# Issue order at the phase boundaries of a macaron block: fills, stores, gathers, and the slot at which units enter

**Trace summary.** One profiled execution on the slowest core, in us unless ns is written; L12 is line 12 of the kernel. 1 busy time (PEld: TensorE's weight loads), 2 busy tenths in 40 slices (PEclk: granted clock), 3 DMA queues, 4 the chain that ended last, 5 costly groups with the idle time before them and its releaser, 6 DMA issues.

```text
span 570.9 us, 11722 instructions
## 1 busy us (share of the span) xinstructions
PE 433.2 (76%) x3259; PEld 409.1 (72%) x3259; DVE 228.6 (40%) x976; ACT 220.9 (39%) x565; POOL 302.1 (53%) x363
## 2 busy tenths in 40 slices
PE   3407399998388798899859889889993969867850
PEld 3406299998388798889859779888982958767750
DVE  7690711111012487655441258866451112121216
ACT  4205044443133466554313346665641323333310
POOL 5687677300005787155750587716674167777730
PEclk9999999999878999998987999999997889999985
DMA  8983477665456653243735565214454565565607
GB/s 209 278 257 100 134 245 229 204 197 171 124 172 193 187 174 93 62 132 117 220 117 190 180 210 154 85 62 149 155 185 127 181 195 165 166 191 165 201 23 217
DMA packets 95753, 94.36 MB, mean 165 GB/s; under 512 B 13090, under 2 KB 68424, under 8 KB 95692
## 3 DMA queue, kind: packets, MB, share of 16 engines
q1 hardware_dynamic: 87278, 76.57, 43.2%
q0 software_dynamic: 8416, 17.06, 10.3%
HBM read 28.12 MB, written 25.03 MB: 93 GB/s over the span
## 4 chain that ended last, share of the span: by engine, by line
PE 39%; POOL 25%; issue 12%; DMA 10%; DVE 7%; SPq 4%; ACT 2%; DVEq 0%; POOLq 0%
POOL y_units L462 13%; PE bank L738 12%; PE bank L729 12%; POOL slot_rows L413 6%; POOL expert_rows_by_token L470 4%; DMA xg<-slot_rows 3%; PE bank L653 3%; DMA y_units<-expert_rows,result_i 2%; DVE X L1094 2%; PE bank L722 2%; PE bank L642 1%; PE bank L816 1%; POOL rs_a L448 1%; PE bank L760 1%; DMA expert_rows<-yt 1%
## 5 line engine op out<-in xcount | busy, mean ns | idle before, releaser
L738 PE MATMUL bank<-W2s,hT 128*128 x1248 | 177.3, 287 | 30.2 <-DVE yt L1074 27.2
L738 PEld LDWEIGHTS bank<-W2s,hT 128*128 128x128 f32 x1248 | 161.3, 201 | 37.3 <-issue 35.9
L729 PE MATMUL bank<-xT,w1t 128*128 128x128 f32 x1248 | 177.6, 289 | 0.0
L729 PEld LDWEIGHTS bank<-xT,w1t 128*128 128x128 f32 x1248 | 164.4, 205 | 0.0
L462 POOL DMA_INDIRECT y_units<-expert_rows,result_i x96 | 93.5, 974 | 124.2 <-DMA expert_rows<-yt 69.4
L413 POOL DMA_INDIRECT slot_rows<-XN,slot_i x128 | 126.7, 990 | 51.1 <-issue 36.6
L1074 DVE TENSOR_TENSOR yt<-bank,b_all 128x128 f32<-128x128 f32 x156 | 45.5, 291 | 241.4 <-PE bank L738 226.2
L548 ACT ACTIVATE hT<-bank 128x512 f32<-128x512 f32 x156 | 93.2, 597 | 105.1 <-PE bank L729 103.9
L543 ACT ACTIVATE xT<-bank 128x128 f32<-128x128 f32 x156 | 43.4, 278 | 161.3 <-PE bank L722 157.8
L722 PE MATMUL bank<-ident,xg 128*128 128x128 f32 x156 | 45.8, 294 | 33.7 <-DMA xg<-slot_rows 30.0
L1094 DVE SCALAR_TENSOR_TENSOR X<-y_units,gate,X 128x128 f32<-128x128 f32 x128 | 39.3, 348 | 44.4 <-DMA y_units<-expert_rows,result_i 37.2
(11 more groups left out here) (147 smaller groups left out, 416.2 us busy)
## 6 DMA issues: line engine op xcount, KB each, us to landing
w1t<-W1s SPq DMA_DIRECT2D x156, 256.0 KB
xg<-slot_rows SPq DMA_DIRECT2D x156, 66.0 KB, 1.9
expert_rows<-yt SPq DMA_DIRECT2D x117, 64.0 KB
slot_rows<-fill SPq DMA_DIRECT2D x32, 66.0 KB, 1.9
X<-in_L_attn_x_dram SPq DMA_DIRECT2D x8, 256.0 KB, 4.4
y_units<-in_L_ffn_W_dram SPq DMA_DIRECT2D x2, 1024.0 KB
slot_rows<-XN,slot_i POOLq DMA_INDIRECT x128, 3.8
out_dram<-X SPq DMA_DIRECT2D x16, 128.0 KB
```

Of the source, the lines that this page charges most:

```text
L729: last = M.matmul(bank[1 + n % 2][:, c * P:(c + 1) * P], w1t[:, n % WB, c * P:(c + 1) * P], xT[:, n % 2, :], start=True, stop=True)
L738: last = M.matmul(o, hT[:, n % 2, c * P:(c + 1) * P], w[:, bass.ds(e * F + c * D, D)], start=(c == 0), stop=(c == FC - 1))
```

**Starting point.**

- median of 3 runs: 570.59 us (569.34 to 572.47)
- profiled execution, its time / its span: 574.01 us / 570.9 us
- TensorE (PE) busy: 433.2 us (76%)
- GpSimd (POOL) busy: 302.1 us (53%)
- VectorE (DVE), ScalarE (ACT) busy: 228.6 us (40%), 220.9 us (39%)
- mean granted TensorE clock: 0.939
- chain that ended last, by engine: PE 39%, POOL 25%, issue 12%, DMA 10%, DVE 7%, SyncE's queue 4%

**Reference program.**

```python
def _L0_ffn_ref(x, router_w, router_b, W1, b1, W2, b2):
    logits = jnp.einsum('bsd,de->bse', x, router_w) + router_b
    topk_scores, topk_idx = jax.lax.top_k(logits, TOP_K)
    topk_gates = jax.nn.softmax(topk_scores, axis=-1)
    ...
    def expert_step(acc, params):
        w1, bb1, w2, bb2, c = params
        h = jax.nn.relu(jnp.einsum('bsd,df->bsf', x, w1) + bb1)
        y = jnp.einsum('bsf,fd->bsd', h, w2) + bb2
        return (acc + y * c[..., None], None)
...
x = x + 0.5 * _L0_ffn_ref(_layernorm(x), ...)
x = x + _L0_attn_ref(_layernorm(x), ...)   # q, k = elu + 1; per head context = k^T v; out = q context / (q . sum k)
x = x + 0.5 * _L0_ffn_ref(_layernorm(x), ...)
```

**Modification.** Spare-tile fills are issued apart from the region-end fills; those of phase 1 move into phase 0's loop (after tiles 8 and 12), the spare fills of phases 1 to 3 too (after tiles 16, 18, 20). The region-end fills of phases 2 and 3 stay at the phase's start, without the spare fill. There, stores of all results but the last three are issued ahead of the waits, the last three behind the first three loads; the register loads of a phase's first rows and experts stand before the waits on fills and scatters. TensorE waits for the first table only before phase 0, and for each later one at the unit that uses the bank. AFTER is 7 instead of 9. In phase 3 four token tiles (8 gathers) are gathered ahead of the first scatter, the others one token tile per three result tiles instead of two, the combines come every six result tiles instead of four, and the outputs' stores are issued within the loop.

```diff
+    FINAL, OUT_AT, EARLY = 6, 16, 4
-    AFTER = 9
+    AFTER = 7
 @@ sync
-            def fill_ends(phase):
-
-                if phase == 0:
-                    sp.wait_ge(s_dvc, 1)
-                    sp.wait_ge(s_const, 1)
-                sp.wait_ge(s_end, phase + 1)
-                for e in range(0, E, 4):
-                    for row in rows_of(sp, ends, phase, e, e + 4):
-                        sp.dma_start(xs[phase][bass.ds(row, P), :], fill[:, :]).then_inc(s_fill[phase], 16)
+            def fill_spare(phase):
+
                 sp.dma_start(xs[phase][DUMP:ROWS, :].rearrange("(t p) d -> p t d", p=P),
                              fill[:, :].unsqueeze(1).to_broadcast([P, SPARE, DW])).then_inc(s_fill[phase], 16)
+
+            def fill_ends(phase, experts):
+
+                for row in rows_of(sp, ends, phase, experts.start, experts.stop):
+                    sp.dma_start(xs[phase][bass.ds(row, P), :], fill[:, :]).then_inc(s_fill[phase], 16)
...
-            in_rows = []
-            for n in range(TILES + STORE_LAG):
-                if n < TILES:
-                    phase, k = n // SH, n % SH
-                    if k == 0:
-                        fill_ends(phase)
-                        sp.wait_ge(s_row, phase + 1)
-                        sp.wait_ge(s_eid, phase + 1)
-                        if phase == 0:
-                            sp.wait_ge(s_wc, 2)
-                        sp.wait_ge(s_fill[phase], 16 * (E + 1))
-                        sp.wait_ge(s_disp[phase], 16 * TH * K)
-                    if k % 4 == 0:
-                        in_rows = list(rows_of(sp, row0, phase, k, min(k + 4, SH)))
-                        experts = list(experts_of(sp, n))
-                    load(n, in_rows[k % 4])
-                    copy_w1(n, experts[k % 4])
-                m = n - STORE_LAG
-                if 0 <= m < 3 * SH:
-                    store(m)
-            for u in range(HU):
+            QUARTERS = [slice(e, e + 4) for e in range(0, E, 4)]
+            sp.wait_ge(s_dvc, 1)
+            sp.wait_ge(s_const, 1)
+            fill_spare(0)
+            sp.wait_ge(s_end, 1)
+            for q in QUARTERS:
+                fill_ends(0, q)
+            stored = 0
+            for n in range(TILES):
+                phase, k = n // SH, n % SH
+                if k == 0:
+                    if phase >= 2:
+                        sp.wait_ge(s_end, phase + 1)
+                        for q in QUARTERS:
+                            fill_ends(phase, q)
+                        while stored < n - 3:
+                            store(stored)
+                            stored += 1
+                    sp.wait_ge(s_row, phase + 1)
+                    sp.wait_ge(s_eid, phase + 1)
+                if k % 4 == 0:
+                    in_rows = list(rows_of(sp, row0, phase, k, min(k + 4, SH)))
+                    experts = list(experts_of(sp, n))
+                if k == 0:
+                    if phase == 0:
+                        sp.wait_ge(s_wc, 2)
+                    sp.wait_ge(s_fill[phase], 16 * (E + 1))
+                    sp.wait_ge(s_disp[phase], 16 * TH * K)
+                load(n, in_rows[k % 4])
+                copy_w1(n, experts[k % 4])
+
+                if phase >= 2 and k < 3:
+                    store(stored)
+                    stored += 1
+                while stored < min(n - STORE_LAG + 1, 3 * SH):
+                    store(stored)
+                    stored += 1
+
+                if n in (8, 12):
+                    if n == 8:
+                        sp.wait_ge(s_end, 2)
+                    fill_ends(1, QUARTERS[(n - 8) // 4])
+                if n in (16, 18, 20):
+                    fill_spare(n // 2 - 7)
+                u = (n - 3 * SH - OUT_AT) // FINAL
+                if n >= 3 * SH + OUT_AT and (n - 3 * SH - OUT_AT) % FINAL == 0 and u < HU:
+                    store_out(u)
+                    out_stored = u + 1
+            for u in range(out_stored, HU):
                 store_out(u)
 @@ gpsimd
+                for j in range(EARLY):
+                    if s == TILE_SLOT[3 * SH] + j:
+                        gather(1, j // PT, j % PT)
                 for n in tile_at(s, 4):
-                    if n >= 3 * SH:
+                    m = n - 3 * SH
+                    if m >= 0:
                         scatter_y(n)
-                        m = n - 3 * SH - 1
-                        if m >= 0 and m % 2 == 0 and m // 2 < TH:
-                            gather(1, m // 2 // PT, m // 2 % PT)
+                        j = EARLY + (m - 1) * PT // FINAL
+                        if m >= 1 and (m - 1) * PT % FINAL == 0 and j < TH:
+                            gather(1, j // PT, j % PT)
 @@ tensor
-            pe.wait_ge(s_row, 2)
+            pe.wait_ge(s_row, 1)
...
-                if u == HU:
-                    pe.wait_ge(s_row, 3)
+                if u % HU == 0:
+                    pe.wait_ge(s_row, u // HU + 2)
 @@ vector
-                    m = n - 3 * SH - 4
-                    if m >= 0 and m % 4 == 0 and m // 4 < HU:
-                        combine_gathered(1, m // 4)
+                    m = n - 3 * SH
+                    if m >= 4 and (m == 4 or m % FINAL == 0) and m // FINAL < HU:
+                        combine_gathered(1, m // FINAL)
+                        combined = m // FINAL + 1
+            for u in range(combined, HU):
+                combine_gathered(1, u)
```

**Outcome.** Change in run time: -3.2%.

The kernel takes 552.75 us (median of 4 runs, 552.64 to 555.03) against 571.53 us before (4 runs in the same measurement): ratio 0.9684, 95% interval 0.9642 to 0.9727. The forecast was 543 us.

The account below looks back on a forecast made before the run. Three engines limit in turn: TensorE in tiles, GpSimd in gathers and scatters, SyncE's in-order queue. Gains 8 (fills) + 1 (TensorE's start) + 4 (register loads) + 2 + 5 (slot) + 7 (last phase) = 27 us, about 543; 8 in 10 between 527 and 557.

Parts of the forecast that it names:

- Two terms of the sum: Fills moved into phase 0, 8 us net; units entering two slots earlier, 2 us in phase 1 and 5 in phase 2.
- The last phase: Phase 3: stores ahead of loads start GpSimd's gathers some 8 us sooner, holding SyncE costs about 1; net 7 us.
- save little more: Phase 3: later combines, no longer right behind their gathers, add little to the some 8 us from the earlier start.
- The fills: Between phases 0 and 1: fills issued inside phase 0 close some 14 us, SyncE's issue time takes 6 back; net 8.
- The slot: Units entering two slots earlier bring last scatters forward up to 5 us per phase; credited 2 in phase 1, 5 in phase 2.
- The scatters as the limit of phase 2's start: Before phases 2 and 3 the scatters end last; 2 us pass from the last landing, near 296.6, to the first load.
- holding SyncE for the last results: Last phase: holding SyncE for the last two results of phase 2 costs about 1 us.
- Register loads: Before phases 2 and 3: register loads leave the stretch between last scatter and first load, 2 us each time, 4 in all.
- TensorE's start: Start of the kernel: TensorE starts earlier, needing rows of table 0 only; 1 us.

**Why the prediction was right, and where its sum was not.**

The direction, and that the time would lie between 527 and 557 us, were right: 543 us was forecast, a gain of 27, and 552.75 us was measured, a gain of 18.8 against 571.53 us. Two terms of the sum, 15 us together, were worth nothing that the runs resolve, and one was too small. That the time lay in the range owes something to luck: the last phase gave 4 us more than forecast, and part of the rest of the gain can't be assigned to any one edit.

**Main cause.** The measured gain has its largest part in the last phase, 11.2 us of the 19.9 between the two profiled spans, and it needs two things together: the stores issued ahead, so that the last phase's gathers can start, and an order in which GpSimd never waits for VectorE. From its first tile to the end the last phase took 129.8 us before and 118.6 after; with only the old order put back, which leaves the early stores without it, it took 128.2, and with only the late stores put back 126.4. With the stores alone put back to eight tiles behind the loads the kernel took 560.56 us; with the last phase's order alone put back it took 559.18 us; with the moved fills and the slot both put back it took 552.77 us, as the whole change does. GpSimd's 71 indirect transfers (gathers and scatters) there stand 1.3 us apart (90.8 us for 70 steps in the kernel after; 102.8 us before, from 450.22 to 553.01), and their last one sets the end: with the stores put back they took 90.7 us as well, began 7.4 us later, and the span was 6.7 us longer. The change makes them no fewer; it begins them earlier and keeps them without gaps: the first gather comes 11.2 us behind the phase's first load instead of 20.0, and combines no longer wait for gathers issued just ahead of them (4.8 us in one wait instead of 28.6 us in eight). The outputs' stores within the loop gave nothing here: from the last scatter to the end it is 18.5 us, 17.9 before. The profile's chain names TensorE for most of this stretch after the change, because the result that a scatter near the end needs (523.04 to 523.34) is ready just when GpSimd gets to it (523.38, after the usual 0.30 us idle): the two engines are now about equally the limit, so that more speed in one of them alone should give little; no run tried it.

The Trainium skill, Perfetto Trace Analysis, section "GPSIMD Engine Instruction", advises to time GpSimd instructions by the spacing of their starts and not by the reported duration. The trace agrees that this matters: in the last phase after the change, durations of 0.94 to 1.13 us stand on starts 1.24 to 1.43 us apart, and only the spacing gives the stretch.

**The last phase: mechanism right, size wrong (7 us forecast, 11.2 measured).** The forecast had GpSimd as the limit and about 8 us from the earlier start; the first gather comes 8.8 us sooner behind the phase's first load. It failed where it took GpSimd to be nearly never idle once started, so that later combines would "save little more": before the change the 71 transfers took 12 us longer than without gaps, and with the order alone put back they still begin early (440.49 us) but take 10 us longer, and the kernel is 6.4 us slower. VectorE handles combines and tile results in one stream, so a combine that waits for a gather holds the result that the next scatter needs.

**The fills: 8 us forecast, nothing measured that the runs resolve.** The fills, which write the unused rows of a phase's slot table, moved from the starts of the phases into phase 0. The forecast had 14 us from the gap that this closes, and gave 6 back for the time that SyncE needs in phase 0 to issue them. The first was too large and the second too small: with only the fills put back, TensorE's wait ahead of phase 1 was 8.97 us instead of 2.32, phase 0, first tile to last, took 79.9 us instead of 87.0, phase 1 began at 156.99 us instead of 157.39, and the kernel took 550.52 us. So the move closed 6.7 us and cost 7.1. In phase 0 SyncE issues load, W1 copy, store and register loads only just ahead of TensorE, so time added there is TensorE's. SyncE's stream in the kernel after, with four fills between a store and the next load, and then without:

```profile
77.53 0.59 SPq L321 DMA_DIRECT2D expert_rows<-yt  x1
78.93 1.91 SPq L305 DMA_DIRECT2D slot_rows<-fill  x4
81.02 0.35 SPq L312 DMA_DIRECT2D xg<-slot_rows  x1
...
82.07 0.59 SPq L321 DMA_DIRECT2D expert_rows<-yt  x1
82.84 0.34 SPq L312 DMA_DIRECT2D xg<-slot_rows  x1
```

From the end of the store to the load it is 2.90 us instead of 0.18. Over the five places where fills were put in (2.90, 2.87, 0.69, 0.82 and 0.68 us) the excess is 7.1 us, as much as the fills lengthened phase 0 by.

The Trainium skill, DMA: Bandwidth & Descriptors, section "Issuing engines are not separate DMA queues", says that the time a sequencer takes to initiate a DMA is usually small relative to the DMA itself. For one load the trace agrees (0.35 us of issue against 1.75 us until it landed, at 146.70), but here it is the sum over a stream that counts: load, copy and store take SyncE 1.8 us a tile (94.39 to 96.19) and every fourth tile's register loads 1 to 2 us more (97.80 to 98.95, 144.64 to 146.70), against TensorE's 1.9 us a tile (118.71 to 120.61), so that stream had no room.

**The slot: 7 us forecast (2 in phase 1, 5 in phase 2), about 1 measured, within the scatter of the runs.** Units enter two slots earlier, so that their scatters end sooner. With units back at slot 9 the kernel took 553.95 us. Entering earlier does win 4.1 us in phase 2, but loses 3.6 in phase 1 and its boundary. In phase 1 the gathers could not start earlier, since they wait for the last store of phase 0, which SyncE still issued eight tiles behind: first gather at 175.52 us against 176.13 before. So the first combine, now two slots earlier in VectorE's stream, waited 8.5 us there (at most 1.7 in phase 1's combines at slot 9), and TensorE behind it 8.4 us for a result of VectorE:

```profile
182.41 1.26 DVE L1126 SCALAR_TENSOR_TENSOR X<-y_units,gate,X 128x128 f32<-128x128 f32 x4 [8.54 <-DMA y_units<-expert_rows,result_i]
```

This was tested: with the stores ahead in phase 1 as well, the waits of those combines fell from 10.8 to 1.5 us, and the kernel took 545.35 us, 7.4 us less. Three quarters of what the prediction had in excess (9.75 us) is thus there to be had; the change left it behind one late store.

**The scatters as the limit of phase 2's start: wrong after the change.** The forecast let scatters that end 5 us earlier bring the loads forward. In the kernel after, the last scatter was issued 5.0 us earlier and the first load 0.8: SyncE was issuing stores ahead of that load, and waited with the fifth for a result of the phase that was just ending. The chain in the kernel after, from that result to the first load (L237 and L231 are the register loads of rows and experts):

```profile
294.87 0.30 DVE yt L1106
...
295.18 0.32 SPq L321
...
295.61 1.01 SPq L237
...
296.65 0.87 SPq L231
...
297.78 1.83 DMA xg<-slot_rows
```

With the stores late the first load of phase 2 went out at 292.76 us instead of 297.78, and its first tile came at 296.31 instead of 299.65. The forecast had about 1 us for holding SyncE for the last results; at this boundary the early stores cost 5.0 us at the load and 3.3 at the tile, at phase 3's start 1.1, and they earn it back behind it.

**Register loads (4 us) and TensorE's start (1 us): the sizes are there, but the first is hidden in the kernel after.** The first tile of all comes 2.1 us earlier. The register loads were not undone alone. Where the scatters do come last their move shows: from the last scatter's issue to the first load of phases 2 and 3 it took 4.3 and 4.4 us before, and 2.5 and 2.5 with units back at slot 9, the 2 us each that were forecast. In the kernel after they stand behind the stores, and so still between the last awaited result and the load (the 1.01 and 0.87 us above).

How the 8.7 us gained by phase 3's start divide stays open. No single one of the parts put back cost what it should have there: phase 3 began at 430.98 to 433.79 us in every kernel with a part put back, against 432.41 in the kernel after and 441.14 before. Either stores, fills and slot stand in for each other, or the gain lies in the parts that no run put back, the register loads and TensorE's earlier start.

**What to carry to other kernels.**

Before work is moved out of a gap, look at the engine that issues it in the stretch where it is to go: if that stream is just ahead of the consumer, the gap is only spread out. An earlier place in the schedule is worth something only once the last input of its first step is earlier too, so follow that step back to the transfer it waits for and move that first. Where one in-order engine serves both a pipeline and a side task, put enough distance between the side task's fetch and its use, or its wait becomes the pipeline's.

**What the runs showed of the hardware.**

A drained pipeline costs more than its gap: at the start of phase 3 after the change TensorE had waited 3.08 us, and the granted clock between 430 and 442 us was 0.86 against 0.97 in the stretch before it (302 to 430 us); the first block of eight matmuls there took 1.71 us (432.89) and a later one 0.89 (450.00), the lower and the higher of the clock's two levels (1.2 and 2.4 GHz). Unlooked for was how unequal the landing of one 66 KB tile load is: 1.75 us at 146.70, but 4.41 us at 96.19 and 4.44 us at 112.10 in the same phase. The last of these stood right behind a 462 KB fill, the one at 96.19 ahead of any such fill, so the fill can't be the whole reason; it stays open.
